# Statistics of three layer norms beside the last residual additions, and a GpSimd memset at a later point

**Trace summary.** The page is one execution under the profiler, slowest core; times in us unless marked ns, Lnnn a source line. Parts: engine busy times, 40 slices in busy tenths (PEclk is TensorE's granted clock), DMA queues, the critical chain, the costliest instruction groups (busy, mean ns, idle before and its releaser), DMA issues.

```text
span 943.7 us, 27844 instructions
## 1 busy us (share of the span) xinstructions
PE 884.4 (94%) x11562; PEld 591.5 (63%) x11562; DVE 396.8 (42%) x877; ACT 445.3 (47%) x826; POOL 34.4 (4%) x56
## 2 busy tenths in 40 slices
PE   6899996999999799999999999999999997679998
PEld 4788884677767545566666665666666664555555
DVE  4667775455444633223232332323232331555444
ACT  2777772232223233665656656555556555342111
POOL 0111110000000000000000000000000000300000
PEclk9999997999999899999999999999999999689999
DMA  4333331111126000324342433324342424001321
GB/s 131 63 62 62 62 83 69 45 44 44 51 104 184 1 0 1 55 56 80 69 69 48 75 75 67 66 53 80 70 80 40 70 36 109 0 2 39 95 67 40
DMA packets 57707, 57.80 MB, mean 61 GB/s; under 512 B 13716, under 2 KB 53652, under 8 KB 56468
## 3 DMA queue, kind: packets, MB, share of 16 engines
q1 hardware_dynamic: 57620, 56.49, 26.6%
HBM read 41.95 MB, written 0.52 MB: 45 GB/s over the span
## 4 chain that ended last, share of the span: by engine, by line
PE 80%; ACT 5%; DVE 5%; DMA 4%; issue 3%; SPq 2%; DVEq 1%
PE banks L1044 10%; PE banks L985 8%; PE banks L1012 7%; PE banks L869 6%; PE banks L1059 6%; PE banks L800 6%; DMA qaT<-r_heads 3%; ACT wa L1430 3%; PE banks L846 3%; PE banks L817 3%; PE banks L876 3%; PE banks L752 2%; PE banks L926 2%; PE banks L694 2%; PE banks L703 2%
## 5 line engine op out<-in xcount | busy, mean ns | idle before, releaser
L1430 ACT ACTIVATE wa<-banks 128x1024 f32<-128x1024 f32 x192 | 186.1, 1021 | 130.9 <-PE banks L1044 130.9
L1044 PE MATMUL banks<-q1bd,k1n 32*128 32x256 f32 (+1 forms) x1664 | 118.7, 399 | 8.9 <-ACT wa L1430 5.3
L1012 PE MATMUL banks<-w,big 128*32 128x256 f32 x1664 | 109.6, 382 | 0.0
L985 PE MATMUL banks<-big,w 128*32 128x384 f32 (+1 forms) x1024 | 103.7, 524 | 0.0
L1059 PE MATMUL banks<-wa,big 128*32 128x128 f32 x3072 | 101.5, 273 | 0.0
L1059 PEld LDWEIGHTS banks<-wa,big 128*32 128x32 f32 x3072 | 87.5, 110 | 15.3 <-issue 1.0
L1044 PEld LDWEIGHTS banks<-q1bd,k1n 32*128 32x128 f32 (+1 forms) x1664 | 73.9, 180 | 33.2 <-ACT wa L1430 13.0
L1012 PEld LDWEIGHTS banks<-w,big 128*32 128x32 f32 x1664 | 50.2, 110 | 59.1 <-issue 38.6
L1820 DVE COPY big<-banks 128x256 f32<-128x256 f32 x100 | 42.4, 424 | 100.6 <-PE banks L1012 99.8
L869 PE MATMUL banks<-xnT,ffn_w 128*128 128x512 f32 x136 | 62.1, 610 | 0.0
L985 PEld LDWEIGHTS banks<-big,w 128*32 128x32 f32 x1024 | 27.0, 110 | 51.2 <-issue 51.2
(11 more groups left out here) (285 smaller groups left out, 1247.8 us busy)
## 6 DMA issues: line engine op xcount, KB each, us to landing
big<-in_ctxT SPq DMA_DIRECT2D x24, 384.0 KB, 4.5
qaT<-r_heads SPq DMA_DIRECT2D x96, 96.0 KB, 3.3
wa<-in_wa SPq DMA_DIRECT2D x8, 1024.0 KB, 4.8
ffn_w<-in_gu SPq DMA_DIRECT2D x17, 256.0 KB, 2.7
big<-in_ctxT SPq DMA_DIRECT2D x8, 512.0 KB, 4.6
qaT<-r_heads SPq DMA_DIRECT2D x28, 128.0 KB, 3.9
ctx_k<-in_ctxT SPq DMA_DIRECT2D x27, 128.0 KB, 2.0
ctx_v<-in_ctxT SPq DMA_DIRECT2D x26, 128.0 KB, 2.0
```

What stands on the lines that cost most here:

```text
L985: mm = pe.matmul(key_bank(n, m)[own, 0:w], w1[:, 1, c, m * P + q * QR:m * P + (q + 1) * QR], ctxc[j][:, :, c, :], start=(c == 0), stop=(c ...
L1012: mm = pe.matmul(value_bank(b, t)[own], ctxc[j][:, t - CHUNK[j], c, own], w1[:, 2, c, :], start=(c == 0), stop=(c == DC - 1), skip_group_c ...
L1044: mm = pe.matmul(bank[4 + q][0:keys, m * 256:(m + 1) * 256], k1n[j % 2][own, m, o:o + keys], q1bd[u][own, m, :, :].rearrange("p h q -> p ( ...
L1430: act.activation(p1_half(t, m)[0:keys, :], pair[2 + m][0:keys, :], ACT.Exp, scale=HD1 ** -0.5).then_inc(p1_ready, 1)
```

**Starting point.**

| | us |
|---|---|
| time, median of 3 runs (lowest, highest) | 946.98 (946.27, 947.96) |
| the profiled execution's own time | 945.49 |
| its span | 943.7 |
| TensorE busy in it | 884.4 (94%) |
| VectorE busy | 396.8 (42%) |
| ScalarE busy | 445.3 (47%) |
| GpSimd busy | 34.4 (4%) |
| mean granted clock of TensorE | 0.974 |
| granted clock, 311 to 316 | 1.00 |
| 318 to 324 | 0.50 |
| 324 to 325 | 0.67 |
| 325 to 330 | 1.00 |
| 842 to 844 | 0.87 |
| 844 to 853 | 0.50 |
| 853 to 854 | 0.64 |
| 854 to 860 | 1.00 |

**Reference program.**

```python
x = x + _L0_xattn_ref(_layernorm(x), ctx_2048, mask, ...)   # stage 1
x = x + _L0_attn_ref(_layernorm(x), W_K, W_Q, W_V, W_O)      # stage 2, 16 heads of 128
x = x + _L0_ffn_ref(_layernorm(x), ...)                      # stage 3, routed FFN
x = x + _L1_xattn_ref(_layernorm(x), ctx_2048, ...)          # stage 4
x = x + _L1_attn_ref(_layernorm(x), w_attn, w_out)           # stage 5
x = x + _L1_ffn_ref(_layernorm(x), ...)                      # stage 6, 16 experts and a shared one

def _layernorm(x, axis=-1, eps=1e-05):
    m = jnp.mean(x, axis=axis, keepdims=True)
    v = jnp.var(x, axis=axis, keepdims=True)
    return (x - m) / jnp.sqrt(v + eps)
```

**Patch.**

- GpSimd's memset waits for the second block of up-projections of stage 3 in place of the first centred tile of stage 3.
- Stage 2 to 3: the last pair of heads leaves VectorE's loop, and its two additions stand in the layer norm, each ahead of the statistics of its half.
- Stage 4 to 5: the four additions are split in the same way, two ahead of each half's statistics.
- Stage 5 to 6: the statistics of tiles 0 and 1 with their aggregates, and `bn_stats` of tile 2, stand ahead of the addition of tile 3.

```diff
             def l1_xattn():
-                pool.wait_ge(xn_ready, TT * LN_AT[3] + 1)
+                pool.wait_ge(e_projected, 2)
                 pool.memset(v1[:, :, :, :, 2 * HD1:], 1.0).then_inc(v1_ones, 1)
...
                 for i in (2 * h, 2 * h + 1):
                     ins = v.bn_stats(stats[:, i, :], x[:, i, :])
                 chain(ins)
+                variances(h)
+
+            def variances(h):
                 for i in (2 * h, 2 * h + 1):
                     ins = v.bn_aggr(mv[:, i, :], stats[:, i, :])
                 ins.then_inc(var_ready, 1)
...
-            def layernorm(stage, sums=None):
-                for h in range(2):
-                    if sums:
-                        sums(h)
-                    statistics(stage, h)
+            def layernorm(stage, sums=None, early=False):
+                if early:
+                    chain(v.bn_stats(stats[:, TT - 1, :], x[:, TT - 1, :]))
+                    variances(1)
+                else:
+                    for h in range(2):
+                        if sums:
+                            sums(h)
+                        statistics(stage, h)
                 for i in range(TT):
                     center(stage, i)
...
                         for u in range(2):
                             v.wait_ge(a_mixed, 2 * n + u + 1)
                             v.tensor_copy(zaT[:, u, :], bank[1 + 3 * u]).then_inc(zaT_ready, 1)
+                        if last and k == 1:
+                            break
                         for j in range(2):
-                            v.wait_ge(a_out, 2 * n + j + 1)
-                            ins = v.tensor_tensor(x[:, 2 * j:2 * j + 2, :], x[:, 2 * j:2 * j + 2, :],
-                                                  bank[2 + 3 * j].rearrange("p (t f) -> p t f", t=2), ALU.add)
+                            ins = add_pair(n, j)
                         ins.then_inc(a_added, 1)
                         v.wait_ge(a_added, n + 2)
-                    chain.leave(began, HA // 4)
+
+                with v.Fori(0, HA // 4 - 1) as i:
+                    began = chain.enter(i, 2 * PER_PAIR)
+                    pairs(i, False)
+                    chain.leave(began, HA // 4 - 1)
+                pairs(HA // 4 - 1, True)
+
+            def add_pair(n, j):
+                v.wait_ge(a_out, 2 * n + j + 1)
+                return v.tensor_tensor(x[:, 2 * j:2 * j + 2, :], x[:, 2 * j:2 * j + 2, :],
+                                       bank[2 + 3 * j].rearrange("p (t f) -> p t f", t=2), ALU.add)
+
+            def add_last_pair(j):
+                chain(add_pair(HA // 2 - 1, j))
...
-                for i in range(TT):
+
+            def add_products1(h):
+                for i in (2 * h, 2 * h + 1):
                     v.wait_ge(o1_turned, i + 1)
                     ins = v.tensor_tensor(x[:, i, :], x[:, i, :], bank[i][:, 0:D], ALU.add)
                 chain(ins)
...
                 add(2)
+                v.wait_ge(b_added, TT - 1)
+                statistics(6, 0)
+                v.bn_stats(stats[:, TT - 2, :], x[:, TT - 2, :])
                 add(3)
                 v.wait_ge(b_added, TT)
...
-                layernorm(3)
+                layernorm(3, add_last_pair)
...
-                layernorm(5)
+                layernorm(5, add_products1)
                 l1_attn()
             if 6 in stages:
-                layernorm(6)
+                layernorm(6, early=True)
```

More of the change, by code:

```diff
@@ L1766, in l0_attn, with pairs @@
                 PER_PAIR = 2
-                with v.Fori(0, HA // 4) as i:
-                    began = chain.enter(i, 2 * PER_PAIR)
+                def pairs(i, last):
                     for k in range(2):
```

**Effect.** About level: a run takes 0.38% less time than it did.

| | before | after |
|---|---|---|
| median (lowest, highest), 13 runs each | 946.52 (945.02, 947.96) | 943.21 (939.82, 946.18) |
| ratio, 95% interval | | 0.9962 (0.9952 to 0.9971) |
| the profiled execution's own time | 945.49 | 943.21 |
| its span | 943.7 | 941.4 |
| mean granted clock | 0.974 | 0.978 |

The change takes 3.6 us off (0.38%, interval 2.7 to 4.5 us, the ratio times 946.52). Run again beside later kernels it had a ratio of 0.9972 (0.9961 to 0.9984), which is 2.6 us (1.5 to 3.7). Both intervals hold 3 us. TensorE executes the same 11,562 products in both, in the same order; the time is in the gaps between them and in the clock.

A forecast was written before the change was run, and what follows sets the result against it. VectorE was taken to bound the kernel at each changed boundary, TensorE waiting for the first centred rows. Savings of 1.48 + 0.30 + 0.05 + 1.30 = 3.1 us gave 944.0 us, range 942.3 to 945.9 us.

The forecast's parts named there:

- The memset: Ahead of the layer 0 FFN: GpSimd's memset lengthens VectorE's four centrings to 2.91 us from 1.43; moving it saves 1.48 us.
- The memset's new place: Behind the second expert block: nothing on VectorE's path meets the memset, since VectorE then waits for TensorE.
- The split additions at the end of stage 2: First half's statistics between the two additions fill a 0.18 us wait and remove 0.21 us, less a step: 0.30 us.
- At the end of stage 4: Ahead of the attention of layer 1: VectorE is busy throughout, so the new order saves 0.05 us at most.
- The statistics ahead of the last addition of stage 5: Ahead of the last FFN: three statistics and a pair of aggregates fit VectorE's 2.20 us wait; 1.30 us saved.
- The clock as the way to the other side: After both gaps: unchanged clock rise halves or eats the gain, with peeled-code stalls 947.9 us; sooner return adds a microsecond.
- half speed after the second gap: After the gap ahead of the last FFN: TensorE's clock stays at half speed until about 853.4.
- the peeled pair: Last pass of VectorE's loop: peeling adds no work; the opposing case has instruction-supply stalls, with the clock 947.9 us.

**Why the prediction came out as it did.**

The prediction was 3.1 us from four terms, 944.0 us in all; 943.2 us was measured, 3.6 us (2.7 to 4.5) off the time before, and 2.6 us (1.5 to 3.7) in a second set. Its sum held, two of its steps did not, and it held in part by luck: against the trace before, the clock took 0.8 us of VectorE's saving in stage 3 and added some 1.1 us to it in stage 6.

The main cause is the shorter time of VectorE between the last residual addition and the first products of the next stage, in which TensorE has nothing to do. A higher clock in stage 6 has a share in it. In two traces of the changed kernel the router's first product of stage 3 comes 6.05 and 6.14 us behind the last pair's first addition in place of 7.96, and that of stage 6 comes 3.56 and 3.55 us behind the last addition in place of 5.31. One by one:

- The memset, 1.48 us forecast. GpSimd's memset of 2.01 us had held one of VectorE's four centrings. Moved away alone it made the centrings 1.42 us long in place of 2.91, brought the router 1.45 us sooner and made the kernel 1.8 us (0.2 to 3.5) faster. A memset 1.70 us longer at the old place held the centrings for another 1.71 us. So the hold is shown in both directions; what is left of it at the kernel's end depends on the clock. The Trainium skill, on its page "SBUF — State Buffer", section "Who interferes with whom", says that VectorE and GpSimd share one pair of SBUF ports, which one instruction holds for its whole length while the other is blocked, and that `tensor_scalar` can be such an instruction; by that rule the delay grows one for one with the memset, and the trace agrees (1.71 us for 1.70). Which ports the centring held no trace here shows.
- The memset's new place, where nothing on VectorE's path was to meet it because VectorE waits for TensorE then: this step failed in its reason. The memset runs from 332.86 to 334.67 us, and VectorE multiplies at 333.47, inside it. The product took its usual 0.69 us. So the place is free because that instruction, with one operand in PSUM, isn't held, and not because VectorE is idle. The same section says that a VectorE instruction with at most one SBUF input outside the two-port modes doesn't contend with GpSimd; the 0.69 us agrees.
- The split additions at the end of stage 2, 0.30 us forecast: 0.31 us alone. At the end of stage 4, 0.05 us forecast: 0.07 us (3.54 us in place of 3.61 from the first addition to the centring). VectorE was busy there already, so a new order bought next to nothing. With these two parts alone the kernel's ratio was 0.9996 (0.9982 to 1.0010).
- The statistics ahead of the last addition of stage 5, 1.30 us forecast: mis-sized. What stays behind the last addition was put at 0.57 us and took 0.63, so VectorE's own saving was 1.25 us (1.08 in place of 2.33 us from the addition to the centring), but the router came more than that sooner. With this part alone it came after 3.69 us and in the whole change after 3.56 and 3.55; the kernels without it have 5.31, 5.18, 5.16 and 5.19. Against the last three that is 1.5 us alone and 1.6 in the whole change. Against the trace before it is 1.62 and 1.75, but there the clock fell unusually early, 0.6 us behind the last addition, where in the seven other traces it fell 2.7 to 3.5 us behind it. TensorE's transposes start sooner, lie wholly or in part ahead of the clock's fall to 1.2 GHz, and took 1.47 to 1.60 us where the kernels without this part have 1.83 to 1.97. No term of the sum has this.
- The clock as the way to the other side. The prediction had it that the clock may rise no sooner than before, and eat gain, or come back sooner and add a microsecond. Both happened, each at one boundary. In stage 3, in both traces of the changed kernel and in one with the split additions of stage 2 undone, TensorE's work from the router to the transposed logits took 4.59 us, against 3.77 and 4.00 in two kernels with the old boundary. Of the 1.91 and 1.82 us at the router 1.09 and 1.00 were left at the logits. But with the memset moved alone the same work took 2.87 us. In stage 6 the kernels with the old end of stage 5 have 4.58 to 4.59 us, both traces of the changed kernel 3.96 and 3.88, with 3.4 us at 1.2 GHz in place of the 6.8 of three others and 10.2 of the trace before; two other kernels with the same end of stage 5 have 4.59 and 4.58, with 6.8 us. What sets the moments of the clock's fall and rise wasn't isolated. The Trainium skill's page "TensorE: Matmul & The Clock Gate", in its Part 1, says that the moment of the clock's rise varies from run to run of one kernel. The traces agree that it varies: the kernel with the memset moved alone and the one with the split additions of stage 2 undone have the same code at this boundary, and 2.87 and 4.59 us.
- How much of the gain is the clock's. The mean granted clock was 0.9787 over the 12 runs of the second set and 0.9767 over the 23 of the kernel before beside them. A straight line through time against mean clock, read at 0.978, gives 943.2 us for the one and 944.7 for the other. By this rough estimate some 1.5 us of the 2.6 us come at a like clock and the rest with the higher one. VectorE's savings in the trace are 3.2 us; 0.8 us of them went in stage 3 to work at 1.2 GHz, and where the rest went stays open.
- The prediction has half speed after the second gap until about 853.4 us. The mean of 0.64 from 853 to 854 puts the rise at 853.7; no term of the sum uses it.

That the peeled pair might cost something was considered small; it is. Pairs follow one another at 18.97 us peeled or not.

**What to carry to other kernels.**

Between two stages look at the one engine that everybody waits for, and move onto its idle time whatever doesn't need the last piece: here three quarters of a layer norm's statistics fitted into a wait of 2.20 us, while the same reordering where the engine had no idle time brought 0.07 us. Filler work on GpSimd isn't free because GpSimd is idle: look at what VectorE runs in the same microseconds, and start the filler where VectorE waits or has an instruction that the trace shows not to be held, here a product with one operand in PSUM. A shorter pause of TensorE can be worth more than its length, since the clock may not have fallen yet, or less, since the earlier work may run at the lower clock. But of such sub-microsecond gains only the stretch between two like instructions tells, over several traces, and not the span.

**What the runs showed of the hardware.**

- A float32 `tensor_scalar` from SBUF to SBUF on VectorE that starts during a GpSimd memset waits for the memset's end: 1.49 us for a memset of 2.01 us, 3.20 us (4.62 less 1.42) for one of 3.71 us. One that is under way when the memset starts isn't held (0.41 us). A `tensor_tensor` with one operand in PSUM isn't held (0.69 us in four traces).
- The memset itself is longer beside the centrings: it took 2.00 to 2.01 us there and 1.80 to 1.81 us at its later place, in three and in four traces. Why wasn't tested.
- Strided ones for 2048 elements took 2.01 us, the whole region of 4096 elements 3.71 us, both beside the centrings.
- The kernel's runs scatter by up to 0.7% (939.82 to 946.18 us for the changed one). The granted clock is one source: the same code reached the last pair of stage 2 at 314.76 us in one trace, with 10.2 us at 1.2 GHz ahead of it, and at 316.32 us in the other, with 13.7 us. At the start of stage 6 TensorE spent 3.4, 6.8 or 10.2 us at 1.2 GHz in eight traces of near-identical kernels.
